# Swapping q's and k's rows for the rotary step by a PE matmul instead of a DMA

**Trace summary.** The page is one execution under the profiler, slowest core; times in us unless marked ns, Lnnn a source line. Parts: engine busy times, 40 slices in busy tenths (PEclk is TensorE's granted clock), DMA queues, the critical chain, the costliest instruction groups (busy, mean ns, idle before and its releaser), DMA issues.

```text
span 1964.4 us, 31878 instructions; the slowest of 8 cores (1940.9 to 1964.4 us)
## 1 busy us (share of the span) xinstructions
PE 1585.0 (81%) x9795; PEld 750.3 (38%) x9795; DVE 1525.7 (78%) x1358; ACT 1137.7 (58%) x1524; POOL 1095.0 (56%) x549
## 2 busy tenths in 40 slices
PE   4587687677787718778888788887799999989999
PEld 4344344344444413333322222222134444464444
DVE  6799999999999956788798899998748888861101
ACT  6588888877788744455378788998613333320000
POOL 0199999989999903334555566566515555550000
PEclk9689989989888858899969889899779999999999
DMA  6811011611112175775333333367572233257453
GB/s 162 201 38 34 22 34 34 108 54 55 33 33 66 33 214 149 193 202 159 98 112 110 100 114 113 107 151 155 130 137 64 69 81 81 60 115 187 135 133 90
DMA packets 235448, 204.64 MB, mean 104 GB/s; under 512 B 142033, under 2 KB 188594, under 8 KB 234738
## 3 DMA queue, kind: packets, MB, share of 16 engines
q1 hardware_dynamic: 230482, 193.74, 38.1%
q0 software_dynamic: 4032, 8.72, 2.8%
q10 hardware_dynamic: 768, 0.14, 0.0%
HBM read 111.60 MB, written 58.26 MB: 86 GB/s over the span
## 4 chain that ended last, share of the span: by engine, by line
PE 40%; DVE 19%; issue 15%; DVEq 8%; ACT 7%; DMA 6%; SPq 3%; POOL 1%; ACTq 1%; POOLq 0%
PE ps L1714 14%; DVE h_s L994 12%; PE ps L1826 8%; DVEq L1049 3%; PE ps L1817 3%; PE ps L1489 3%; PE ps L1510 2%; PE ps L1292 2%; DVEq L1077 2%; ACT dA_s L861 2%; PE ps L1513 2%; ACT prob L1581 2%; DMA swp<-raw 1%; PE ps L1532 1%; DMA q_v<-x_scr 1%
## 5 line engine op out<-in xcount | busy, mean ns | idle before, releaser
L1014 POOL TENSOR_TENSOR hc_s<-h_s,C_b 128x1024 bf16<-128x1024 f32 x256 | 549.8, 2149 | 126.9 <-DVE h_s L994 107.8
L1581 ACT ACTIVATE prob<-ps,shf_p 128x1024 bf16<-128x1024 f32 (+1 forms) x320 | 303.4, 996 | 52.1 <-PE ps L1493 33.5
L1061 POOL TENSOR_TENSOR q_v<-q_v,q_rs 128x1024 f32<-128x1024 f32 (+1 forms) x84 | 195.4, 2326 | 242.8 <-DVE q_rs L1053 242.8
L1099 POOL TENSOR_TENSOR q_w<-q_r,q_am 128x1024 bf16<-128x1024 f32 (+1 forms) x132 | 247.4, 1874 | 135.5 <-DVE q_r L1080 131.1
L861 ACT ACTIVATE dA_s<-delta_b,w_acol 128x1024 bf16<-128x1024 bf16 x256 | 289.7, 1138 | 53.7 <-DVE h_s L994 53.3
L994 DVE TENSOR_TENSOR_SCAN h_s<-dA_s,carry,ps 128x1024 f32<-128x1024 bf16 x128 | 289.1, 2322 | 7.8 <-PE ps L712 6.3
L994 DVE TENSOR_TENSOR_SCAN h_s<-dA_s,ps 128x1024 f32<-128x1024 bf16 x128 | 280.8, 2265 | 16.1 <-PE ps L712 13.0
L712 PE MATMUL ps<-diag,uT_s 128*128 128x128 bf16 x2048 | 171.9, 232 | 140.9 <-DVE h_s L994 139.7
L712 PEld LDWEIGHTS ps<-diag,uT_s 128*128 128x128 bf16 x2048 | 136.9, 104 | 245.7 <-issue 236.5
L1489 PE MATMUL ps<-qT,kT 64*128 64x512 bf16 (+3 forms) x640 | 126.6, 388 | 84.0 <-ACT prob L1581 75.9
L1733 ACT ACTIVATE g_s<-ps 128x512 f32<-128x512 f32 (+1 forms) x96 | 53.8, 560 | 217.5 <-PE ps L1714 129.0
(11 more groups left out here) (167 smaller groups left out, 2516.8 us busy)
## 6 DMA issues: line engine op xcount, KB each, us to landing
q_v<-w_gate SPq DMA_DIRECT2D x22, 512.0 KB, 4.0
q_v<-w_up SPq DMA_DIRECT2D x22, 512.0 KB, 4.0
hq_scr<-q_w SPq DMA_DIRECT2D x40, 256.0 KB, 2.1
xa<-x SPq DMA_DIRECT2D x16, 512.0 KB, 10.6
C_b<-c_scr SPq DMA_DIRECT2D x32, 256.0 KB, 10.5
xp_s<-x SPq DMA_DIRECT2D x16, 512.0 KB, 5.2
x_scr<-xp_s SPq DMA_DIRECT2D x16, 512.0 KB, 3.2
q_v<-x_scr SPq DMA_DIRECT2D x16, 512.0 KB, 4.5
```

The costliest lines, as they stand in the source:

```text
L1014: pool.tensor_tensor(slot(P.t["hc_s"], s % 5, HF), slot(P.t["h_s"], s % 3, HF), slot(P.t["C_b"], n, HF), Alu.mult).then_inc(P.sem("sc_hc"), 1)
L1061: pool.tensor_tensor(blocks(slot(P.t["q_v"], k % 3, 1024)[:, 0:w], w), blocks(src, w), rs, Alu.mult).then_inc(P.sem("q_v"), 1)
L1099: pool.tensor_tensor(blocks(slot(P.t["q_w"], k % 3, 1024)[:, 0:w], w), blocks(slot(P.t["q_r"], k % 2, 1024)[:, 0:w], w), am, Alu.mult).the ...
L1581: act.activation(both_heads(slot(P.t["prob"], V % 4, 1024), lo), both_heads(P.bank(2 * (V % 2), 2), lo), Act.Exp, bias=P.t["shf_p"][:, g:g ...
```

**Old kernel.**

| | before |
|---|---|
| time, median of 3 | 1963.35 us (1960.6 to 1965.31) |
| profiled execution | 1966.26 us |
| its span, slowest core | 1964.4 us |
| PE busy | 1585.0 us (81%) |
| DVE busy | 1525.7 us (78%) |
| ACT busy | 1137.7 us (58%) |
| POOL busy | 1095.0 us (56%) |
| DMA traffic | 204.64 MB |
| granted TensorE clock, mean by core | 0.905 to 0.913 |
| span by core | 1940.9 to 1964.4 us |

**Reference program.**

```python
def _rotate(x, cos, sin):
    x1 = x[..., 0::2]
    x2 = x[..., 1::2]
    rx1 = x1 * cos - x2 * sin
    rx2 = x1 * sin + x2 * cos
    return jnp.stack([rx1, rx2], axis=-1).reshape(x.shape)
...
qkv = (x @ w_qkv).reshape(b, n, 3, N_HEADS, D_HEAD)
...
q = _rotate(q, cos, sin)
k = _rotate(k, cos, sin)
```

**Change tried.** The constant `c_swap`, a 128 x 128 permutation made from the identity, exchanges the blocks of 32 rows. PE multiplies `raw` by it into the two banks that the unit's eviction has freed; this stands in the program of PE behind the first ten matmuls of the next unit. DVE reads the exchanged rows from PSUM for the sine product, which now comes before the cosine product. The banks are free for unit m + 2 only when the sine product of unit m is done. The four DMAs per unit are gone.

```diff
--- before.py
+++ after.py
@@ -162,7 +162,7 @@
 
     ("wqk", 128, 4 * 1024, BF16, 141 * K), ("wv0", 128, 4096, BF16, 149 * K), ("wv1", 128, 4096, BF16, 191 * K),
     ("cos_t", 128, 2 * HF, BF16, 157 * K), ("sin_t", 128, 2 * HF, BF16, 161 * K), ("raw", 128, 2 * HF, BF16, 165 * K),
-    ("swp", 128, 2 * HF, BF16, 169 * K), ("sq_s", 128, 2 * HF, BF16, 1280), ("nm", 128, 128, F32, 5376),
+    ("swp", 128, 2 * HF, BF16, 169 * K), ("sq_s", 128, 2 * HF, BF16, 1280), ("nm", 128, 128, F32, 5376), ("c_swap", 128, 128, BF16, 5888),
 
     ("avT", 128, 8 * T, BF16, 44 * K), ("prob", 128, 4 * 1024, BF16, 141 * K), ("av_s", 128, 8 * 512, F32, 149 * K),
     ("rcp_s", 128, 512, F32, 165 * K), ("c_pick", 128, 512, F32, 167 * K), ("c_comb", 128, 72, BF16, 169 * K),
@@ -1255,13 +1255,26 @@
     pool.wait_ge(P.sem("wv_in"), 32)
 
 
+def qk_swap(P, pe, m):
+
+    pe.wait_ge(P.sem("qk_evicted"), m + 1)
+    if m == 0:
+        pe.wait_ge(P.sem("swap_made"), 1)
+    for j in range(2):
+        mm = pe.matmul(P.bank(2 * (m % 2) + j), P.t["c_swap"][:],
+                       slot(P.t["raw"], m % 2, HF)[:, j * 512:(j + 1) * 512], start=True, stop=True)
+    mm.then_inc(P.sem("rot_swapped"), 1)
+
+
 def qk_unit(P, pe, m):
     t = P.t
     dc, qk, hf = m // 4, m // 2 % 2, m % 2
     pe.wait_ge(P.sem(f"wqk_in{dc % 2}"), 16 * (2 * (dc // 2) + 2))
     if m >= 2:
-        pe.wait_ge(P.sem("qk_evicted"), m - 1)
+        pe.wait_ge(P.sem("rot_sine"), m - 1)
     for kc in range(8):
+        if kc == 5 and m >= 1:
+            qk_swap(P, pe, m - 1)
         for j in range(2):
             mm = pe.matmul(P.bank(2 * (m % 2) + j), slot(t["wqk"], 2 * (dc % 2) + qk, 1024)[:, kc * 128:(kc + 1) * 128],
                            t["xn2T"][:, kc * T + hf * HF + j * 512:kc * T + hf * HF + (j + 1) * 512],
@@ -1284,10 +1297,12 @@
     vh, kp = vu // 8, vu % 8
     b = 2 * (vu % 2)
     pe.wait_ge(P.sem("wv_in"), 16 * (vh + 1))
-    pe.wait_ge(P.sem("qk_evicted"), min(31 + vu, 32))
+    pe.wait_ge(P.sem("rot_sine"), min(31 + vu, 32))
     if vu >= 2:
         pe.wait_ge(P.sem("v_evicted"), vu - 1)
     for kt in range(2):
+        if vu == 0 and kt == 1:
+            qk_swap(P, pe, 31)
         for kc in range(8):
             mm = pe.matmul(P.bank(b + kt), t["xn2T"][:, kc * T + (2 * kp + kt) * 128:kc * T + (2 * kp + kt + 1) * 128],
                            t[f"wv{vh}"][:, kc * 512:(kc + 1) * 512], start=(kc == 0), stop=(kc == 7))
@@ -1354,17 +1369,20 @@
     t = P.t
     dc, qk, hf = m // 4, m // 2 % 2, m % 2
     raw, sw = slot(t["raw"], m % 2, HF), slot(t["swp"], m % 2, HF)
-    dve.wait_ge(P.sem("qk_evicted"), m + 1)
     dve.wait_ge(P.sem(f"rot_tab{hf}"), 32 * (m // 4 + 1))
-    dve.wait_ge(P.sem(f"rot_swapped{m % 2}"), 64 * (m // 2 + 1))
+    dve.wait_ge(P.sem("rot_swapped"), m + 1)
+    dve.tensor_tensor(sw, P.bank(2 * (m % 2), 2), slot(t["sin_t"], hf, HF), Alu.mult).then_inc(P.sem("rot_sine"), 1)
     dve.tensor_tensor(raw, raw, slot(t["cos_t"], hf, HF), Alu.mult)
-    dve.tensor_tensor(sw, sw, slot(t["sin_t"], hf, HF), Alu.mult)
     dve.drain()
     dve.tensor_tensor(t["kT" if qk else "qT"][:, dc * T + hf * HF:dc * T + (hf + 1) * HF], raw, sw,
                       Alu.add).then_inc(P.sem("rot_done"), 1)
 
 
 def qkv_vector(P, dve):
+    ident = P.t["c_identb"][:].rearrange("p (g s i) -> p g s i", g=2, s=2)
+    swap = P.t["c_swap"][:].rearrange("p (g s i) -> p g s i", g=2, s=2)
+    dve.tensor_copy(swap[:, :, 0, :], ident[:, :, 1, :])
+    dve.tensor_copy(swap[:, :, 1, :], ident[:, :, 0, :]).then_inc(P.sem("swap_made"), 1)
     dve.memset(P.t["q_am"][:], 0.0)
     dve.drain()
     for m in range(48):
@@ -1434,17 +1452,10 @@
         for p in qkv_steps(m):
             step_sync(P, sp, p)
         if m < 32:
-            s = m % 2
             if m // 2 % 2 == 0:
                 if m >= 4:
                     sp.wait_ge(P.sem("rot_done"), m - 1)
                 table_load(P, sp, m)
-            sp.wait_ge(P.sem("qk_evicted"), m + 1)
-            if m >= 2:
-                sp.wait_ge(P.sem("rot_done"), m - 1)
-            for g in range(4):
-                sp.dma_start(out=slot(t["swp"], s, HF)[32 * g:32 * g + 32, :],
-                             in_=slot(t["raw"], s, HF)[32 * (g ^ 1):32 * (g ^ 1) + 32, :]).then_inc(P.sem(f"rot_swapped{s}"), 16)
```

**Predicted.** PE and VectorE waiting for each other in order bound the q and k stage: 11.3 to 11.5 us per pair against 10.8, sixteen pairs adding 8 to 11 us, less a little: about +7, 1970 us, 8 in 10 between 1953 and 1982.

**Outcome.** Run time went up by 1.2%.

| | before | after |
|---|---|---|
| ratio to the kernel before, 95% interval | | 1.012 [1.0086, 1.0154] |
| profiled execution | 1966.26 us | 1983.55 us |
| its span, slowest core | 1964.4 us | 1982.0 us |
| mean span of the 8 cores | 1955.0 us | 1973.7 us |
| DMA traffic | 204.64 MB | 196.24 MB |

The kernel is 1.2% slower, some 24 us (17 to 30 us by the interval). In two of the four runs one die stood at a granted clock of 0.84 to 0.86; the ratio rests on the other two, 1983.55 and 1989.78 us. The two last rows of the table are taken from each core's matmul rows, as here: 910.5 - 737.3 = 173.2 us before, 192.0 us after. The stage of q, k and v grew by 22.1 us; the v units kept their length (60.4 and 60.8 us). In the same two executions the mean span grew by 18.7 us, so there the stage holds the whole loss.

The account below looks back on a forecast made before the run.

Parts of the forecast that it names:

- The loop: In the q and k stage: PE waits for a sine product, then ten matmuls, swap, next sine product; 11.3 to 11.5 us.
- The sine product from PSUM at 1.16 us: In the q and k rotation: VectorE's sine product, now reading PSUM, takes 1.16 us instead of 0.68.
- 11.3 to 11.5 us per pair: In the q and k stage after the change: summed loop time for two units, against 10.8 us before.
- 10.8 us per pair before: In the q and k stage before the change: 173 us for 32 units, so 10.8 us for two units.
- the 8 to 11 us of the sum: In the q and k stage: sixteen pairs, each 11.3 to 11.5 us against 10.8, add 8 to 11 us.
- "Less a little" for lighter traffic: In the q and k stage: less traffic lets the quantization's loads land sooner, taking a little off the added 8 to 11 us.
- The rival of 1946 us: In the q and k stage: early swap, VectorE never idles, 9.7 us per pair, some 17 us back; faster had chance 0.25.
- The stretched products falling into VectorE's idle time: In the q and k rotation: the few stretched products (1117 ns mean against 684 typical) fall into VectorE's idle during ten matmuls.

**Why the prediction had the right side and a third of the size.**

The forecast was 1970 us, 7 us slower, from 1953 to 1982; the ratio says some 24 us slower, about 1987 us.

**Main cause, as measured.** The swap by PE made VectorE and PE wait for each other once per pair of units, with ten matmuls ahead of the swap and a sine product that reads PSUM. The stretch of the q and k units grew from 171.3 to 192.2 us (mean of the cores), the whole stage by 22.1 us; a steady pair of units (the mean of the ten pairs behind the stage's one long pair, on 8 cores) grew from 10.56 to 12.13 us. Of this growth of 1.57 us, 0.89 is the lower clock that PE's pauses brought: with the pauses filled the pair took 11.24 us. The other 0.68 us is the loop of waits and the longer product at full clock. With the swap moved ahead of the wait and of the ten matmuls, and nothing else, it fell to 179.9 us; with the sine product reading SBUF alone, to 176.8 us; with both, to 170.9 us and the ratio to 0.9995. The two overlap: 12.3 and 15.4 us alone, 21.3 together. The granted clock rose in each of these repairs as well (from 810 to 920 us 0.95 to 1.00 by core, against 0.91 to 0.94), so these gains hold a part of the clock's. With the swap four matmuls later it rose to 212.8 us.

**The loop (right).** The prediction had PE waiting for a sine product, ten matmuls, the swap, and the next sine product on one chain. The trace after shows it, with 42.6 us of PE waiting and 31.9 us of VectorE waiting.

**The sine product from PSUM at 1.16 us (right).** It took 1.22 us.

**11.3 to 11.5 us per pair (right at full clock only; this is the step that failed).** The prediction priced the ten matmuls at 2.26 to 2.5 us: full clock, or about the kernel's mean granted clock of 0.91. In the change they took 2.32 us in a pair of 11.56 us and 3.47 us in one of 12.77 us. The low clock came at the worst place: PE pauses about 3 us per pair for the sine product, and in about half the pairs the granted clock then fell to 0.50 (1.2 GHz) within the ten matmuls on which VectorE waits. Such pairs last 12.5 to 12.9 us, the others 11.2 to 11.6. With ten matmuls whose result nobody reads put into the pause, the granted clock read 1.00, pairs lasted 11.2 us, and the stretch fell by 7.0 us. The Trainium skill, "TensorE: Matmul & The Clock Gate", section "What's actually happening", says that the throttled state is the default and activity releases it; the trace agrees: 0.93 granted from 810 to 925 us with the pauses, 1.00 with PE kept busy. A pause alone does not decide it: one of 2.75 us was followed by the low clock, one of 3.10 us was not.

**10.8 us per pair before (too high, a smaller miss).** The prediction divided the whole stage by 16. That mean holds one pair of 17.4 us in which all engines wait for late loads (789.49 to 806.88 us), and it was compared with a loop that has no such pair; the change has one too, 16.0 us in the mean of the cores. The steady pair of before is 10.56 us. So at full clock the growth is 11.24 - 10.56 = 0.68 us per pair, 10.9 us over sixteen, at the upper end of the 8 to 11 us of the sum; with the clock as it was it is 1.57 us per pair. Sixteen of these are 25 us; 20.9 were measured; the long pair, for one, came out 1.7 us shorter in the change.

**"Less a little" for lighter traffic, from 8 to 11 down to 7 (a term without a row).** The traffic fell by 8.4 MB. On the slowest cores the pair with the late loads stayed at 17.3 us against 17.4, in the mean of the cores it fell from 17.7 to 16.0 us. That is of the forecast size, but this pair took 19.5 us in the kernel with the pauses filled, with the same transfers, so the runs do not show that the traffic did it.

**The rival of 1946 us (did not come).** It had the swap come so early that VectorE never idles, took VectorE's 9.7 us as the pace of a pair, and let the 34.8 us of waits for the swapped rows come back as 17. The kernel before without any swap gained 14.5 us: 156.8 us for the stretch, and 0.9922 of the time. VectorE's own pace there is 10.15 us per pair, and with the swap early and the sine product from PSUM 10.62. Neither the change nor the version with the swap early and the sine product from SBUF reached the 156.8 us; for the latter 14.1 us stay open, in part seen as pairs of 13 to 14 us behind a late table.

**The stretched products falling into VectorE's idle time (right).** In the change a cosine product lasts 1.63 us beside GpSimd's product, and behind it VectorE still waits 0.68 us or more for the swap.

**What to carry to other kernels.**

When a copy by DMA is replaced by work on a busy engine, write down the new loop of waits and what stands in program order ahead of the new instruction: here its place, ahead of ten matmuls or behind them, was worth 12.3 us, with the same work. Compare steady pair with steady pair, taken from the timeline, and carry the stalls of before over until a row shows that they go. Where PE pauses just ahead of matmuls on which others wait, price those at both clock levels, not at the mean.

**What the runs showed of the hardware.**

- More matmuls made the stage faster: 160 of them in PE's pauses raised the granted clock from 0.91 to 0.94 (810 to 920 us, by core) to 1.00 on all 8 cores, with PE busy 103 to 105 of the 110 us, and took 7.0 us off the stretch.
- The sine product from PSUM was never held up beside GpSimd: 1211 to 1225 ns in 32 cases. The bf16 products from SBUF ranged from 678 to 2422 ns before. This is the lock of the Trainium skill, "SBUF — State Buffer", section "SBUF: two separate sides": VectorE and GpSimd share one pair of ports, the one that starts first holds it for its whole instruction, and a VectorE instruction with two SBUF inputs asks for it. The trace agrees. Before the change, then after it:

```profile
811.64 2.19 POOL L1099 TENSOR_TENSOR q_w<-q_r,q_am 128x1024 bf16<-128x1024 f32 x1 [0.51 <-DVE q_r L1080]
...
811.95 2.42 DVE L1361 TENSOR_TENSOR swp<-swp,sin_t 128x1024 bf16<-128x1024 bf16 x1
```

```profile
846.15 1.93 POOL L1099 TENSOR_TENSOR q_w<-q_r,q_am 128x1024 bf16<-128x1024 f32 x1 [0.51 <-DVE q_r L1080]
...
846.99 1.63 DVE L1375 TENSOR_TENSOR raw<-raw,cos_t 128x1024 bf16<-128x1024 bf16 x1
```

Both held products start while GpSimd's runs and end 0.54 us behind its end (814.37 against 813.83 us, 848.62 against 848.08 us). Before the change it is mostly the sine product (mean 1117 ns, the cosine product 772), after it the cosine product (mean 1092 ns), so reading one operand from PSUM moved most of the hold-up to the next product and did not remove it.
